# Graph-network layer: edge gathers that add into the masked sums, in place of a VectorE add

**Profile.** One profiled execution on the slowest core, in us unless ns is written; L12 is line 12 of the kernel. 1 busy time (PEld: TensorE's weight loads), 2 busy tenths in 40 slices (PEclk: granted clock), 3 DMA queues, 4 the chain that ended last, 5 costly groups with the idle time before them and its releaser, 6 DMA issues.

```text
span 563.0 us, 8965 instructions
## 1 busy us (share of the span) xinstructions
PE 497.6 (88%) x3098; PEld 451.9 (80%) x3098; DVE 465.0 (83%) x901; ACT 349.8 (62%) x947; POOL 254.5 (45%) x253
## 2 busy tenths in 40 slices
PE   0098985989999898869999999999999999999991
PEld 0048875889999898869888888888888888888991
DVE  4888879997989899898999989989989989792220
ACT  1864683857678685765856667568566885644230
POOL 2456334444463828376375571862844805102021
PEclk9999998999999999998999999999999999999997
DMA  2856333444261626546246451561452515001010
GB/s 95 273 144 179 107 130 121 156 145 141 85 230 45 216 84 184 208 152 209 58 146 214 148 180 64 167 223 45 161 187 66 157 47 174 19 1 38 1 38 19
DMA packets 18837, 71.13 MB, mean 126 GB/s; under 512 B 4571, under 2 KB 5755, under 8 KB 18776
## 3 DMA queue, kind: packets, MB, share of 16 engines
q0 software_dynamic: 15408, 65.72, 35.3%
q1 hardware_dynamic: 3378, 4.79, 3.0%
HBM read 64.09 MB, written 6.85 MB: 126 GB/s over the span
## 4 chain that ended last, share of the span: by engine, by line
PE 55%; DVE 20%; ACT 11%; issue 5%; DMA 5%; POOL 3%; DVEq 0%; POOLq 0%; ACTq 0%
PE l1ps L607 22%; PE l1ps L611 11%; PE yps L625 11%; DVE work L834 6%; PE yps L629 5%; ACT work L438 5%; DVE work L823 4%; DMA work<-in_edge_attr,idx 3%; PE tps L590 3%; PE l1ps L614 3%; ACT cat L407 2%; POOL work L335 2%; ACT hh L449 1%; DVE inl L923 1%; DMA work<-in_dst 1%
## 5 line engine op out<-in xcount | busy, mean ns | idle before, releaser
L335 POOL DMA_INDIRECT work<-in_edge_attr,idx x98 | 121.5, 1239 | 190.5 <-DVE cat L834 145.7
L834 DVE TENSOR_TENSOR work<-work 128x768 f32<-128x768 f32 (+14 forms) x174 | 151.4, 902 | 1.0
L447 ACT ACTIVATE hff<-l1ps,b1e 128x512 f32<-128x512 f32 (+2 forms) x120 | 72.8, 606 | 118.2 <-PE l1ps L614 114.3
L438 ACT ACTIVATE work<-work,mk 128x96 f32<-128x96 f32 x419 | 118.1, 367 | 31.0 <-DMA work<-in_edge_attr,idx 31.0
L607 PE MATMUL l1ps<-inh,w1h 128*128 128x512 f32 (+2 forms) x480 | 116.8, 366 | 5.2 <-ACT hh L449 4.4
L607 PE MATMUL l1ps<-inh,w1l 128*128 128x512 f32 (+2 forms) x480 | 112.5, 357 | 0.0
L611 PE MATMUL l1ps<-inl,w1h 128*128 128x512 f32 (+2 forms) x480 | 111.9, 355 | 0.2 <-DVE inl L923 0.2
L919 DVE TENSOR_TENSOR hl<-hff,hh 128x512 fp32r<-128x512 f32 (+2 forms) x120 | 71.6, 596 | 47.2 <-ACT hh L449 41.7
L349 POOL DMA_INDIRECT out_y<-xr,oidx x49 | 69.9, 1426 | 76.5 <-DVE xr L950 62.5
L625 PE MATMUL yps<-w2h,hh 128*128 128x256 f32 x392 | 99.0, 283 | 0.0
L625 PE MATMUL yps<-w2l,hh 128*128 128x256 f32 x392 | 98.0, 281 | 0.0
(11 more groups left out here) (161 smaller groups left out, 488.3 us busy)
## 6 DMA issues: line engine op xcount, KB each, us to landing
work<-in_L_gnn_W SPq DMA_DIRECT2D x2, 1024.0 KB, 6.4
work<-in_edge_attr,idx POOLq DMA_INDIRECT x98, 5.2
xr<-in_L_gnn_W SPq DMA_DIRECT2D x1, 1024.0 KB, 11.3
xr<-in_x,nid POOLq DMA_INDIRECT x49, 4.0
out_y<-xr,oidx POOLq DMA_INDIRECT x49, 2.6
work<-in_dst SPq DMA_DIRECT2D x1, 415.0 KB
dstp<-in_dst SPq DMA_DIRECT2D x1, 415.0 KB
hff<-in_L_gnn_W SPq DMA_DIRECT2D x3, 128.0 KB, 7.7
```

The source lines that it names most:

```text
L335: pool.indirect_dma_start(out=ell[g % 2][:, at:at + kk * F], out_offset=None, in_=edge, in_offset=bass.IndirectOffsetOnAxis(ap=idx[:, a + ...
L438: last = act.activation(es[g % 2][:, at * F:(at + 1) * F], ell[g % 2][:, src:src + F], ACT.Copy, scale=mk[:, a + j, e:e + 1])
L447: act.activation(hf[C % 2][:, 0:cols], l1ps[C % 2][:, 0:cols], ACT.Relu, bias=b1e[:, m:m + 1])
L834: return V.tensor_tensor(out=slots(buf, n, per, 0, size // 2) if out_ is None else out_, in0=slots(buf, n, per, 0, size // 2), in1=slots(b ...
```

**Old kernel.**

| | before |
|---|---|
| time, median of 3 (lowest to highest) | 566.64 us (565.5 to 567.09) |
| profiled execution | 564.93 us, span 563.0 us |
| PE busy | 497.6 us (88%) |
| VectorE (DVE) busy | 465.0 us (83%) |
| ScalarE (ACT) busy | 349.8 us (62%) |
| GpSimd (POOL) busy | 254.5 us (45%) |
| VectorE adds of the first run, L823 | 52 instructions, 71.0 us |
| edge gathers, L335 | 98 issues, 121.5 us of GpSimd |
| software DMA queue | 65.72 MB, 35.3% of 16 engines' span |

**Computes.**

```python
# x (6250, 256), edge_attr (106250, 96), dst sorted, every node has at least its own loop edge
def _L0_gnn_ref(x, edge_attr, u, W1, b1, W2, b2, edge_index, batch):
    col = edge_index[1]                                    # dst
    out1 = jax.ops.segment_sum(edge_attr, col, num_segments=n)
    cnt = jax.ops.segment_sum(jnp.ones((edge_attr.shape[0], 1)), col, num_segments=n)
    out2 = jax.ops.segment_max(edge_attr, col, num_segments=n)
    out3 = out1 / jnp.maximum(cnt, 1.0)
    h = jnp.concatenate([x, out1, out2, out3, u[batch]], axis=1)
    return jax.nn.relu(h @ W1 + b1) @ W2 + b2 + x          # hidden 1024, out 256

h = jnp.maximum(_layernorm(x, axis=-1), 0.0)
x = x + _L0_gnn_ref(h, edge_attr_96, u, W1, b1, W2, b2, edge_index, batch0)
```

**Modification.** From the third group on (`DMA_SUM = 2`), GpSimd issues, for each tile, one more indirect gather of the first run's first `min(k1, k2)` edges, with `compute_op=ALU.add` and with `es` as its target: the DMA adds these edges to the masked second run. It waits until ScalarE has masked the group, and stands in GpSimd's program behind the gathers of x of its round, ahead of the next edge gathers. VectorE waits for these adding gathers (`added`) and adds the first run's slots from `k2` on alone. The first halving of the maxima gets a function of its own (`max_first`) with a wait of its own behind it; the order of the trees among VectorE's other work stays. The plain gathers of the first run stay too, since the maxima need them.

```diff
+    added = [S(f"added{i}") for i in range(2)]
...
+    DMA_SUM = 2
+
+    def added_count(g):
+        return 16 * sum(groups[c][1] for c in range(DMA_SUM, g + 1) if c % 2 == g % 2)
...
+            def add_edges(g):
+
+                a, n, k1, k2, _, _ = groups[g]
+                pool.wait_ge(masked, g)
+                for j in range(n):
+                    at = j * k2 * F
+                    pool.indirect_dma_start(out=es[g % 2][:, at:at + min(k1, k2) * F], out_offset=None, in_=edge,
+                                            in_offset=bass.IndirectOffsetOnAxis(ap=idx1[:, a + j:a + j + 1], axis=0),
+                                            compute_op=ALU.add).then_inc(added[g % 2], 16)
...
                     gather_x(s + 2, list(range(width(s + 2))))
+                for g in g_of[s + 1] if s + 1 < NB else []:
+                    if g >= DMA_SUM:
+                        add_edges(g)
                 for i, g in enumerate(g_of[s + 1] if s + 1 < NB else []):
...
-            def tree_head(g):
+            def halve(out_, buf, n, per, size, op):
+
+                h = size - size // 2
+                return V.tensor_tensor(out=slots(buf, n, per, 0, size // 2) if out_ is None else out_, in0=slots(buf, n, per, 0, size // 2),
+                                       in1=slots(buf, n, per, h, size), op=op)
+
+            def sum_first(g):
...
+                elif g < DMA_SUM:
+                    dve.wait_ge(masked, g)
                 else:
+                    dve.wait_ge(added[g % 2], added_count(g))
+                for lo in range(0 if g < DMA_SUM else k2, k1, k2):
+                    w = min(k2, k1 - lo)
+                    V.tensor_tensor(out=slots(s, n, k2, 0, w), in0=slots(s, n, k2, 0, w), in1=slots(e, n, k1 + k2, lo, lo + w), op=ALU.add).then_inc(dve_step, 1)
+                    dve.wait_ge(dve_step, next(step))
+
+            def max_first(g):
+
+                a, n, k1, k2, _, _ = groups[g]
+                e = ell[g % 2]
+                if g >= DMA_SUM:
                     dve.wait_ge(masked, g)
-                for lo in range(0, k1, k2):
-                    w = min(k2, k1 - lo)
-                    if lo:
-                        dve.wait_ge(dve_step, next(step))
-                    V.tensor_tensor(out=slots(s, n, k2, 0, w), in0=slots(s, n, k2, 0, w), in1=slots(e, n, k1 + k2, lo, lo + w), op=ALU.add).then_inc(dve_step, 1)
-                dve.wait_ge(dve_step, next(step))
                 if k2 > k1:
...
+                halve(None, e, n, k1 + k2, k1 + k2, ALU.max).then_inc(dve_step, 1)
+                dve.wait_ge(dve_step, next(step))
+
+            def tree_head(g):
+                sum_first(g)
 
             def tree_mid(g):
 
-                a, n, k1, k2, _, _ = groups[g]
-                halve(None, ell[g % 2], n, k1 + k2, k1 + k2, ALU.max)
+                _, n, k1, k2, _, _ = groups[g]
+                max_first(g)
                 halve(None, es[g % 2], n, k2, k2, ALU.add).then_inc(dve_step, 1)
                 dve.wait_ge(dve_step, next(step))
```

**Forecast.** The prediction took VectorE and TensorE to bound the kernel together, with no room for a wait of several microseconds. Its terms, 42 + 20 = 62 us of loss, led to a forecast of 627 us, range 590 to 670.

**After the run.** New time over old: 1.1429, so slower.

| | before | after |
|---|---|---|
| time, median of 10 runs each | 564.26 us | 644.85 us |
| range | 562.7 to 567.09 us | 642.38 to 648.38 us |
| ratio, with 95% interval | | 1.1429 (1.1398 to 1.146) |
| span of the profiled execution | 563.0 us | 641.3 us |
| TensorE busy, granted clock | 497.6 us, 0.981 | 515.4 us, 0.94 |

A forecast was written before the change was run, and what follows sets the result against it.

The forecast's parts named there:

- the term for the early batches: Seven batches where VectorE is the limit: 6 us lost on each, net of the saved 3 us, 42 us together.
- the one for the late batches: Five later batches, where TensorE's slack hides part of the stand-still: 4 us lost on each, 20 us together.
- The adds leave VectorE, near 3 us a batch: VectorE's head: one add of 1.37 us per group goes, about 30 us over 22 groups, near 3 us a batch.
- The adding gathers stand behind those of x, and VectorE stands still for about 10 us, once a batch, at m = 7: Head at m = 7: GpSimd is busy with x gathers until 232.3 us, so VectorE waits from 230 to about 240.
- A landing takes 5.2 us, an issue 1.24: GpSimd's adding gathers: some 45 issues of 1.24 us each; landing 5.2 us, more behind gathers already queued.
- 6 us on each of seven batches, 4 us on each of five later ones: VectorE's stand-stills, net of the saved 3 us: 42 us where VectorE limits plus 20 us later, 62 us in all.
- slack of about one chunk: TensorE in the five later batches: its slack hides part of VectorE's stand-still, leaving 4 us lost on each.
- The second group's adds are issued right behind, are needed 10 us later and should cost little: Second group of a batch: its adding gathers follow the first group's directly, are needed 10 us later, and cost little.
- The rival forecast: VectorE lags until the adds have landed; saved adds remove much of TensorE's 26 us waiting: about 550 us; faster, chance 0.08.

**Why the prediction was right, and where its steps missed.**

The prediction put the kernel at 627 us (590 to 670) from 566.64; it took 644.85 us against 564.26. The direction, the main mechanism (VectorE stands still for the landings) and the range held; the loss is 80.6 us where about 60 were forecast. Part of the closeness is luck: the term for the early batches was too large and the one for the late batches less than half of what came. Two slips of counting change nothing in this: 566.64 and 62 make 629, not 627, and there are 25 groups from the third on, not 22 (the adds went from 52 instructions to 27).

**The main cause.** VectorE works in program order and stands still at the head of a tree (its first adds of a group) until the adding gathers have landed, 18 times and 115.4 us in all; TensorE, busy for 497.6 of 563.0 us before, has little slack and waits behind it. With the adding gathers left in place, but written elsewhere and not waited for, the kernel took 563.62 us, which is the time before. With the wait put into a kernel that makes all its own adds, the time went from 576.74 to 681.96 us. Without any wait, the extra gathers cost 12.6 us, a price that also holds GpSimd's waits for the scratch buffer they were written to, and the left-out adds are worth 13.1 us; these two cancel, and the 81.2 us of the wait remain. The forecast had put the extra gathers at nothing beyond the wait.

**The adds leave VectorE, near 3 us a batch.** Right in work: VectorE is busy for 37.2 us less. Where nothing waits this bought 13.1 us, which the extra gathers took back; between two kernels that both wait the difference was 37.1 us (681.96 to 644.85).

**The adding gathers stand behind those of x, and VectorE stands still for about 10 us, once a batch, at m = 7 (the last of a batch's eight chunks).** Near for the six batches from 258 to 486 us: 10.65, 10.12, 9.46, 9.04, 8.64 and 9.02 us. In the five before them it was 4.1 to 8.0 us, and in the last two 3.4 and 5.9. "Once a batch" missed: five late batches have a second stand-still. The Trainium skill has the general rule, in "DMA: Bandwidth & Descriptors", section "Rules for kernel authors": issue a DMA early and wait for it late. By that rule, this case's runs agree: with the adding gathers issued ahead of the gathers of x the kernel took 626.96 us, and with the head asked for later 610.22 us, both from 644.85.

**A landing takes 5.2 us, an issue 1.24.** Mis-sized. These are the numbers of the plain edge gathers. The adding ones took 1.57 us to issue and 6.0 us to land (medians), and plain ones at the very same place 0.95 and 4.3 us. With plain gathers in place of the adding ones, the waits were 74.4 us in place of 115.4, and the time 604.05 us (one execution): some 41 of the 80.6 us go with the add in the DMA, through 41.0 us less of this wait and whatever GpSimd's shorter issues and the lighter queue add to it. The same page of the Trainium skill, section "Anatomy of one DMA — SWDGE (gpsimd) path", gives a DMA about 2.0 us plus its bytes at 436 GB/s; for a tile's seven slots (344 KB) that is an estimate of 2.8 us. The traces here show more for both kinds, 4.3 and 6.0 us, with other gathers queued ahead.

**6 us on each of seven batches, 4 us on each of five later ones.** The step that failed in size. From head to head, the first seven batches with a stand-still lost 32.2 us between them where 42 were forecast, and the later ones, where TensorE is the limit, 45.2 us where 20 were. The stand-stills behind these losses were 49.9 us in the early part (49.5 of them at first groups) and 68.9 in the late one: 42.1 at five first groups, 3.4 at the batch of tiles 0 and 1, and 23.4 at five second groups. So 0.64 of each microsecond came through in the early part and 0.66 in the late one: TensorE's "slack of about one chunk" hid no more there. What the forecast overlooked is what stands next in VectorE's program: where the next batch has four tiles, as from the seventh on, the low inputs of its fourth tile stand right behind the head, and its first chunk needs them. At 298 us TensorE waited 9.52 of VectorE's 10.12 us for them, and 38.0 us in 6 such waits. With the head moved behind these low inputs this wait vanished and the time was 610.22 us. VectorE then also asked later, and its waits for the adding gathers fell to 66.6 us, so how much of the 34.6 us is due to the place of the wait and how much to its length stays open.

**The second group's adds are issued right behind, are needed 10 us later and should cost little.** Missed. Their mask stands on ScalarE behind the ReLU of the next batch's first chunk, which the first stand-still delays. GpSimd waited 13 us for it and issued them at 307.2 us, 14 us after the last of the first group's, so VectorE stood still again for 4.1 to 6.1 us in each of five late batches, 23.4 us in all.

**What the prediction did not have:** TensorE's clock. TensorE was busy for 515.4 us in place of 497.6, at a granted clock of 0.94 of full speed in place of 0.981. In the stretch from 280 to 320 us, where it was busy for 30.2 of 40 us, the granted clock was 0.87, and it was 1.00 in the same stretch before. Four matmuls of 512 columns took 1.10 us at 289.88 us and 2.07 us at 300.50, right behind the idle time of 9.52 us; from 300.5 to 304 us the granted clock was 0.50, the lower of its two levels (1.2 GHz). So 17.8 us of the 78.3 that the span grew are longer busy time of TensorE, at the lower clock, and 60.5 us are its idle time.

**The rival forecast,** that VectorE falls behind by itself so far that the adds have landed when it asks (about 550 us), did not come about: it asked too early 18 times. Even without any wait for them the gain was nil (563.62 us), though that kernel also had GpSimd waiting 38.5 us for its scratch buffer.

**What to carry to other kernels.**

Work that moves from a busy engine to a DMA can leave a wait behind, and an engine in program order stands still for it wherever the result is asked for before the DMA has landed (here 0.65 of each microsecond reached the kernel's time). Compare the two places on the timelines first, issue queue and landing included, and only then count the work saved (here 13 us saved where nothing waits, 81 lost to the wait). Look also at what stands next in the waiting engine's program: here the next batch's inputs were queued behind the stand-still, and the mask of the next group came late through it, which made a second wait. Take the duration of the very kind of DMA that is to be added: a plain gather's row undersold the adding one.

**What the runs showed of the hardware.**

- An indirect gather that adds into SBUF took GpSimd 1.57 us to issue and 6.0 us to land, a plain one of the same size at the same place 0.95 and 4.3 us (medians of 45). With the same 83.96 MB, the software queue's packets numbered 21888 and took 48.3% of 16 engines' span of 641.3 us; with plain gathers they numbered 19360 and took 43.0% of 601.9 us. That is 310 us of 16 engines against 259.
- 18 MB of extra gathers beside the work, waited for by neither VectorE nor ScalarE, made the kernel 2.3% slower (1.8 to 2.7%), with ScalarE's waits for its plain gathers up from 31.0 to 59.4 us. GpSimd waited 52.1 us for the buffer of these extra gathers, so the traffic alone may cost less.
- Behind 9.52 us without a matmul, TensorE's granted clock was 0.50 for 3.5 us, and four matmuls took 2.07 us in place of 1.10.
